# Causal-window attention: the maximum in eight products of 256 columns, the weights' low part a unit later, and one product moved

**Profiler page.** How to read it: one execution, slowest core, us unless ns; L and a number is a source line. 1 busy time by engine, 2 the same in 40 slices (tenths; PEclk the granted TensorE clock), 3 DMA queues, 4 the chain that set the end, 5 groups by cost and what they waited for, 6 DMA issues and landing times.

```text
span 1549.6 us, 45055 instructions
## 1 busy us (share of the span) xinstructions
PE 1410.4 (91%) x14554; PEld 1028.1 (66%) x14554; DVE 1146.3 (74%) x2870; ACT 1080.2 (70%) x2411; POOL 915.6 (59%) x1422
## 2 busy tenths in 40 slices
PE   2999999999999999999688699999997999999996
PEld 1667667666766766666455366666665788888885
DVE  2677777777777777777589599999996557766664
ACT  1888888888888888888455355666655777777774
POOL 0255556555555655555588799999995244443343
PEclk9999999999999999999989799999997999999999
DMA  8000000000000000000000000000000000000000
GB/s 239 7 9 5 7 5 7 5 6 6 5 7 5 7 5 7 5 5 7 1 1 0 1 1 1 0 0 0 0 0 2 1 14 14 14 7 14 14 14 21
DMA packets 31929, 18.05 MB, mean 12 GB/s; under 512 B 2704, under 2 KB 30480, under 8 KB 31888
## 3 DMA queue, kind: packets, MB, share of 16 engines
q1 hardware_dynamic: 29008, 14.18, 3.3%
q10 hardware_dynamic: 2880, 3.35, 0.7%
HBM read 13.33 MB, written 4.19 MB: 11 GB/s over the span
## 4 chain that ended last, share of the span: by engine, by line
PE 61%; DVE 19%; issue 6%; POOL 5%; ACT 3%; SPq 2%; POOLq 2%; DVEq 1%; ACTq 0%; DMA 0%
PE bank L636 21%; PE bank L445 8%; PE bank L416 8%; PE bank L404 6%; DVE bank L1225 5%; DVE prod L1216 4%; PE bank L425 4%; DVE kvl L1206 3%; PE bank L389 3%; PE bank L434 2%; POOL rs L1333 2%; DVE m L1055 2%; PE bank L465 1%; POOLq L1382 1%; PE bank L409 1%
## 5 line engine op out<-in xcount | busy, mean ns | idle before, releaser
L1055 DVE TENSOR_REDUCE m<-bank 128x4 f32<-128x512 f32 x512 | 328.7, 683 | 52.9 <-PE bank L404 44.2
L762 ACT ACTIVATE probs<-bank 128x1024 f32<-128x1024 f32 x256 | 248.1, 1021 | 61.4 <-PE bank L434 61.4
L1362 POOL TENSOR_TENSOR kx<-kT,cst 128x512 fp32r<-128x512 f32 x128 | 133.3, 1042 | 227.9 <-ACT kT L741 227.9
L744 ACT ACTIVATE qx<-bank,bqs,cst 128x128 f32<-128x128 f32 x512 | 194.2, 478 | 0.0
L1464 POOL TENSOR_TENSOR hal<-gated,hah 128x512 fp32r<-128x512 f32 x64 | 82.2, 1295 | 179.6 <-ACT hah L939 179.6
L445 PEld LDWEIGHTS bank<-probs,vz 128*32 128x32 f32 x4096 | 104.0, 109 | 97.5 <-issue 93.3
L416 PE MATMUL bank<-qx,kT 32*128 32x512 f32 x1024 | 163.5, 617 | 0.0
L1428 POOL TENSOR_TENSOR kv<-va,phi 128x1152 f32<-128x1152 f32 x64 | 156.7, 2448 | 8.9 <-DVE phi L1199 8.4
L404 PE MATMUL bank<-kx,qr 32*128 32x512 f32 x512 | 137.2, 496 | 12.6 <-DVE mxT L1061 11.1
L948 ACT ACTIVATE hid<-bank,scol 128x512 f32<-128x512 f32 x128 | 88.5, 691 | 86.3 <-PE bank L636 86.1
L445 PE MATMUL bank<-probs,vz 128*32 128x128 f32 x4096 | 138.4, 276 | 1.5 <-DVE on L1069 1.5
(11 more groups left out here) (199 smaller groups left out, 3806.6 us busy)
## 6 DMA issues: line engine op xcount, KB each, us to landing
xTw<-in_xT SPq DMA_DIRECT2D x64, 64.0 KB, 1.7
X<-in_x SPq DMA_DIRECT2D x8, 512.0 KB, 10.0
out_y<-X SPq DMA_DIRECT2D x16, 256.0 KB, 2.3
w<-in_h1T ACTq DMA_DIRECT2D x1, 1024.0 KB, 10.6
w<-in_h2T ACTq DMA_DIRECT2D x1, 1024.0 KB, 13.7
cst<-in_cst SPq DMA_DIRECT2D x1, 392.0 KB, 3.6
w<-in_w3T ACTq DMA_DIRECT2D x1, 256.0 KB, 5.9
w<-in_w1T ACTq DMA_DIRECT2D x1, 256.0 KB, 6.3
```

The source lines that it names most:

```text
L744: last = act.activation(qx[r][:, j, :], PJ[:, 0:P], ACT.Identity, bias=bqs[b][:, j:j + 1], scale=cst[:, C_MQ + j:C_MQ + j + 1])
L762: act.activation(probs[b][:, 2 * half:2 * half + 2].rearrange("p g j q -> p (g j q)"), S[:, half * 1024:(half + 1) * 1024], ACT.Exp).then_ ...
L1055: dve.tensor_reduce(m32[b][:, g, 0:J], M[:, g % 2 * 512:(g % 2 + 1) * 512].rearrange("p (j k) -> p j k", k=P), AX.X, ALU.max, negate=True) ...
L1362: pool.tensor_tensor(kx[r][:], kT[r][:].unsqueeze(1).to_broadcast([P, J, P]), cst[:, C_MK:C_MK + J].unsqueeze(2).to_broadcast([P, J, P]), ...
```

**Timings so far.**

| what | before |
|---|---|
| median of 3 runs | 1555.09 us |
| the profiled execution: its own time, its span | 1551.46 us, 1549.6 us |
| TensorE busy over the span | 1410.4 us (91%) |
| VectorE, ScalarE, GpSimd busy over the span | 1146.3, 1080.2, 915.6 us |
| from 100 to 660 us (attention): TensorE busy | 531.60 of 560 us |
| the same stretch: VectorE, ScalarE, GpSimd busy | 420.70, 457.47, 322.55 us |
| granted TensorE clock in that stretch | 1.00 |

**Computes.**

```python
def _mha(x, W_in, b_in, W_out, b_out, mask):
    qkv = x @ W_in.T + b_in
    q, k, v = heads(...)                       # 16 heads of 8 features
    scores = einsum('bhqd,bhkd->bhqk', q, k) * scale + mask   # mask = triu(ones, k=1)
    a = softmax(scores)
    return (a @ v) @ W_out.T + b_out

fused = w[0] * local_out + w[1] * global_out
x = layernorm(x + layernorm(fused) * gamma + beta)
```

**Patch.** The maxima of a group's four heads lie in four rows, and the steps between its blocks in three more. Before, a product for each head picked one row, with 128 columns. Now a product picks two rows for a pair of heads; the transposed maxima are written twice, side by side, each copy multiplied by a mask that keeps only every second head's row, so that the 256 columns hold the two heads. The third rounded product goes from behind the values to the place ahead of them. The low part of the weights is taken in the third unit after the rounding starts and its check in the fourth, the comparison with zero being made once, on the sums, later on.

```diff
@@ constants
-        c[:, C_PICK + j] = p % QUAD == j
+    for e in range(2):
+        c[:, C_PICK + e] = (p % QUAD < J) & (p % QUAD // 2 == e)
+        c[:, C_HALF + e] = (p % QUAD >= J) | (p % 2 == e)
@@ build
-        pick_r = sb("pick_r", [P, J, P], F32R)
+        pick_r = sb("pick_r", [P, 2, P], F32R)
-        mxT = [st(f"mxT{i}", [P, P], F32R) for i in range(2)]
+        mxT = [st(f"mxT{i}", [P, 2, P], F32R) for i in range(2)]
@@ TensorE
-                for j in range(J):
+                for a in range(2):
                     for g in range(G):
                         rows = slice(g * QUAD, (g + 1) * QUAD)
-                        pe.matmul(S[:, g * 512 + j * P:g * 512 + (j + 1) * P], pick_r[rows, j, :], mxT[b][rows, :],
-                                  start=False, stop=False)
+                        pe.matmul(S[:, g * 512 + a * 2 * P:g * 512 + (a + 1) * 2 * P], pick_r[rows, a, :],
+                                  mxT[b][rows].rearrange("p e q -> p (e q)"), start=False, stop=False)
...
                     if here:
                         scores(u, r)
+                    maximum(2)
                     if there(u - 2, UNITS):
                         values(u - 2, b, (r - 2) % RING)
-                    maximum(2)
                     maximum(3)
...
                     if b == 1 and there(w - 2):
+                        if not there(u + 3, UNITS):
+                            pe.wait_ge(v_ready, UNITS)
                         out_project(w - 2, i)
@@ VectorE
-                dve.tensor_copy(mxT[b][:], TR).then_inc(mxT_ready, 1)
+                dve.tensor_tensor(mxT[b][:], TR.unsqueeze(1).to_broadcast([P, 2, P]),
+                                  cst[:, C_HALF:C_HALF + 2].unsqueeze(2).to_broadcast([P, 2, P]), ALU.mult).then_inc(mxT_ready, 1)
...
-            def low_w4(c, part):
+            def low_w4(c):
 
                 cols = bass.ds(c * PIECE, PIECE)
-                if part == 0:
-                    dve.wait_ge(w4_high, c + 1)
-                    link(dve.tensor_tensor(w4l[:, cols], w4[:, cols], w4h[:, cols].bitcast(F32), ALU.subtract))
-                elif part == 1:
-                    link(dve.tensor_scalar(w4[:, cols], w4l[:, cols].bitcast(F32), 0.0, None, ALU.not_equal))
-                else:
-                    dve.tensor_reduce(low_any[:, bass.ds(c, 1)], w4[:, cols], AX.X, ALU.max).then_inc(w4_ready, 1)
+                dve.wait_ge(w4_high, c + 1)
+                link(dve.tensor_tensor(w4l[:, cols], w4[:, cols], w4h[:, cols].bitcast(F32), ALU.subtract))
+
+            def any_low_w4(c):
+                dve.tensor_reduce(low_any[:, bass.ds(c, 1)], w4l[:, bass.ds(c * PIECE, PIECE)].bitcast(F32), AX.X, ALU.max,
+                                  apply_absolute_value=True).then_inc(w4_ready, 1)
...
-                    if c is not None and 2 * i + b:
-                        low_w4(c, 2 * i + b - 1)
+                    if c is not None and i == 1 and b == 0:
+                        low_w4(c)
+                    if c is not None and i == 1 and b == 1:
+                        any_low_w4(c)
```

More of the change, by code:

```diff
@@ L72 @@
 C_PICK = C_SC + 1
-C_STEP = C_PICK + J
+C_HALF = C_PICK + J // 2
+C_STEP = C_HALF + 2
 C_BLK = C_STEP + P
@@ L1027, in _ @@
             dve.tensor_copy(tri_b[:], cst[:, C_TRI:C_TRI + P].unsqueeze(1).to_broadcast([P, J, P]))
-            dve.tensor_tensor(pick_r[:], cst[:, C_PICK:C_PICK + J].unsqueeze(2).to_broadcast([P, J, P]),
-                              cst[:, C_STEP:C_STEP + P].unsqueeze(1).to_broadcast([P, J, P]), ALU.add)
+            dve.tensor_tensor(pick_r[:], cst[:, C_PICK:C_PICK + 2].unsqueeze(2).to_broadcast([P, 2, P]),
+                              cst[:, C_STEP:C_STEP + P].unsqueeze(1).to_broadcast([P, 2, P]), ALU.add)
             for i in range(2):
@@ L1129, in steps @@
                         normalise(u - 2)
-            LINKS = 6
+            LINKS = 5
             windows(dve, steps, link, LINKS)
@@ L1187, in _ @@
             dve.wait_ge(w4_ready, PIECES)
+            link(dve.tensor_scalar(low_any[:], low_any[:], 0.0, None, ALU.not_equal))
             dve.tensor_reduce(low_sum[:], low_any[:], AX.X, ALU.max).then_inc(w4_ready, 1)
```

**Outcome.** The edit saved 0.58% of the run time.

The changed kernel takes 1546.95 us (median of 4 runs, 1545.43 to 1548.73), the kernel before 1555.43 us beside it. The ratio is 0.9942, interval 0.9927 to 0.9958: 8.5 us faster, 0.6%, and 47 us slower than forecast.

The account below looks back on a forecast made before the run. The prediction took TensorE, working in program order, to bound the attention stage: 1555 - 26 (low part) - 55 (wide products) + 26 (early product) + 8 (wider read) = 1508, lowered to 1500 us for shorter turn waits, range 1470 to 1532.

Parts of the forecast that it names:

- The low part a unit later ends a stall of about 26 us: Before the transposition of the maxima: taking the weights' low part later ends nearly all of TensorE's 26.5 us idle time.
- Eight products of 256 columns need about 0.45 us instead of 0.88, 55 us in all: At the maximum's products: half the weight loads take 0.43 us a unit off TensorE, 55 us over 128 units.
- TensorE's time saved is time gained: In the attention stage: TensorE is the busy engine, 531.6 of 560 us, so time taken from its queue shortens the kernel.
- The early product loses its overlap, 0.2 us a unit or 26 us, and VectorE's wait for it ends: Third product alone between scores and values: costs 26 us in all; VectorE's 24.5 us wait in the window ends.
- my sum: Whole kernel: 1555 - 26 - 55 + 26 + 8 = 1508 us, before allowing for shorter waits at the turn of the units.
- The wider read takes about 0.42 us: At the read of the maximum: twice as wide, 0.29 us becomes about 0.42, of which some 8 us in all shows.

**Why the prediction was wrong.**

The forecast was 1500 us (1470 to 1532), and 1546.95 us were measured: the direction was right, the size was not. The main cause of the outcome is that the third rounded product, put ahead of the values, must wait there for VectorE's first reduction to free its bank, and this takes back most of what the later low part of the weights gives. The low part moved later, with nothing else, brought the kernel from 1555.25 to 1522.85 us. The whole change with only this product put back behind the values took 1523.46 us, 23.5 us less than with it. And with the first reduction cut to 8 of 128 keys, TensorE's list being the same, the kernel took 1519.05 us, 27.9 us less and 4.4 us below the kernel with the product put back: without the wait, the product in its new place costs nothing on balance. What kept the kernel from going on to 1500 us is the second and larger miss: the wide products were forecast to bring 47 us with their wider read, and brought 17 us with the early product in place and nothing without it.

Point by point:

- **The low part a unit later ends a stall of about 26 us: right, a little small.** It brought 32.4 us alone (with one VectorE instruction less for each piece). The 26.5 us was the idle time of the transposition's row; in the starts of TensorE's blocks every fourth turn of the units, from the mask to the next unit's first rounded products, was 3.36 us instead of 2.32, and 1.04 us for 32 pieces is 33 us. Idle time ahead of a row counts only from the modelled end of the product before it.
- **Eight products of 256 columns need about 0.45 us instead of 0.88, 55 us in all: the step that failed most.** They took 0.72 us, and the mask, the next block, began 0.16 us earlier, not 0.43. I took half the loads for half the time. The eight loads spanned 0.52 us and the sixteen 0.74, and with half of the columns the stretch from the fourth rounded product to the mask only went from 0.66 to 0.59 us. Of that stretch the 0.20 us from the last product's start to the mask were the same with sixteen, eight wide and eight narrow products. What sets the pace of the rest stays open. "TensorE: Matmul & The Clock Gate" of the Trainium skill (section LDWEIGHTS) says that a load's time follows the columns of the weights and not the contraction. The trace of the kernel before agrees for the products, with 128 columns each: loads with 32 rows took 186 ns (the maximum's) and those with 128 rows 190 to 195 ns (the projections'); but the transposition's loads, of 128 columns and 128 rows too, took 140 ns, so here the columns were not all of it.
- **TensorE's time saved is time gained: wrong without the early product.** Wide products and wide read, added to the later low part, changed nothing (1523.46 against 1522.85 us): the last reductions still ended 1.82 us after the third and fourth product, TensorE waited for them at its transposition, and the wider read added 0.18 us to the next turn in every second unit. With the early product in place they brought 16.9 us (1563.83 with narrow products, 1546.95 with wide ones), where 55 - 8 = 47 us were forecast.
- **The early product loses its overlap, 0.2 us a unit or 26 us, and VectorE's wait for it ends: both came true, but the wait that decides was left out.** VectorE's waits for that product, 24.5 of 560 us before the change, were gone; the 17.7 us that it still waits are for the fourth. With TensorE's own wait taken away, the product cost 0.24 us a unit between the scores and the values (1.59 us from a unit's first rounded products to the values, against 1.35 with the product behind them), and nothing was saved at its old place, where it had run beside the fourth one (from the fourth to the mask 0.67 us with it there and 0.66 without). What the sum put at nothing is this wait of TensorE: the third product shares its bank with the first, and in the new place it came before VectorE had reduced that bank. This cost another 0.23 us a unit (1.82 in place of 1.59 us). On the other side the earlier reductions gave back 0.29 us at the turn of the units (2.37 to 2.08), 37 us in all, for which I had taken only 8 us off my sum. So the product's whole cost, 23.5 us with wide products, came near the 26 us by luck, since the missing wait and the gain at the turn nearly cancel; with narrow products the gain at the turn is 0.13 us (2.15 to 2.02) and the cost 41 us.
- **The wider read takes about 0.42 us: right.** It took 0.425 us on average; the TensorE waits for it went from 8.1 to 18.7 us in the 560 us looked at.

Taken in the order low part, early product, wide products, the forecast's terms were -26, +26 and -47 us, and the measured ones -32.4, +41.0 and -16.9 us. The 30 us missing at the wide products and the 15 us more at the early one make most of the miss; the 8 us by which I went below my sum add to it, and the 6 us that the low part gave beyond its term take from it. With the wide products ahead of the early one the measured terms are -32.4, +0.6 and +23.5 us, so the wide products are the largest miss in either order.

**What to carry to other kernels.**

Before an instruction is moved up in an engine's list, read what its new place makes it wait for: with two banks in turn, the third product is ready only when the first has been consumed, so the length of that reduction, counted from its own start, says how early it can go. Two changes that share a loop are priced together: here a saving on TensorE was worth 0 or 17 us, as VectorE's reductions did or did not end later than TensorE's way to the same point. And a part that looks like a side matter of a change should be measured alone first; the moved low part was worth four times the whole.

**What was unexpected in the hardware.**

Halving the number of products of 32 rows and doubling their columns saved 18% of their span (0.88 to 0.72 us), and the span of their loads fell from 0.74 to 0.52 us, not to half. Halving the columns as well saved 0.07 us more. A rounded product of 512 columns by itself between the scores and the values took 0.43 us from its start to that of the next block, although a pair of them ran in 0.50 us. Put there it cost 0.22 us even when it waited for nothing (0.74 in place of 0.52 us from the last of the scores to the values), and taking it away from beside the fourth product saved nothing (0.66 and 0.67 us to the mask).
